# First attention: first columns loaded first, the exponential's table ahead, the last head pair unrolled

**Trace summary.** How to read it: one execution, slowest core, us unless ns; L and a number is a source line. 1 busy time by engine, 2 the same in 40 slices (tenths; PEclk the granted TensorE clock), 3 DMA queues, 4 the chain that set the end, 5 groups by cost and what they waited for, 6 DMA issues and landing times. The chain is left out here.

```text
span 2792.4 us, 58552 instructions
## 1 busy us (share of the span) xinstructions
PE 2507.9 (90%) x23290; PEld 1396.3 (50%) x23290; DVE 2211.9 (79%) x2739; ACT 1664.0 (60%) x2583; POOL 284.0 (10%) x319
## 2 busy tenths in 40 slices
PE   6999999499999999999999968659898989879878
PEld 2444444255545555555566635224443734666665
DVE  7999999588888988889888761389999526875885
ACT  3011111299999999999999800345554331886652
POOL 0000000000000000000000000177776210000000
PEclk9999999699999999999999979859999999779867
DMA  5142320510110101010101030599999420000003
GB/s 186 51 147 95 136 88 30 140 63 13 37 35 14 45 7 42 7 42 7 45 4 45 9 127 1 139 403 409 402 405 380 158 80 1 6 2 2 2 2 121
DMA packets 89946, 274.12 MB, mean 98 GB/s; under 512 B 11648, under 2 KB 35472, under 8 KB 85536
## 3 DMA queue, kind: packets, MB, share of 16 engines
q0 software_dynamic: 41760, 151.55, 13.8%
q1 hardware_dynamic: 34440, 97.91, 11.6%
q10 hardware_dynamic: 13504, 21.11, 2.2%
HBM read 232.10 MB, written 38.42 MB: 97 GB/s over the span
## 5 line engine op out<-in xcount | busy, mean ns | idle before, releaser
L988 ACT ACTIVATE att_exp<-att_scores,att_affine_now 128x1368 f32<-128x1368 f32 x771 | 1034.9, 1401 | 13.2 <-PE att_scores L919 12.4
L919 PE MATMUL att_scores<-att_q_stack,att_k_stack 128*32 128x456 f16 x9276 | 820.7, 359 | 26.9 <-DMA att_k_stack<-unit_parts 17.9
L953 PE MATMUL att_pv<-att_exp,att_v_stack 128*32 128x456 f32 x4608 | 773.9, 548 | 0.4 <-issue 0.4
L1050 DVE TENSOR_TENSOR att_exp_sum<-att_exp_sum,att_exp 128x1368 f32<-128x1368 f32 x384 | 607.9, 1583 | 20.0 <-ACT att_exp L988 2.4
L919 PEld LDWEIGHTS att_scores<-att_q_stack,att_k_stack 128*32 128x32 f16 x9276 | 347.1, 96 | 398.0 <-ACT att_exp L988 206.5
L933 PE MATMUL att_pv<-att_exp_sum,att_pick 128*32 128x456 f32 x1158 | 539.6, 548 | 0.0
L402 PE MATMUL conv_pm<-conv_points,conv_w_points 128*128 128x504 f32 (+2 forms) x928 | 396.4, 587 | 0.7 <-ACT conv_stage L492 0.7
L1046 DVE TENSOR_TENSOR att_exp_sum<-att_exp 128x1368 f32<-128x1368 f32 x192 | 303.9, 1583 | 113.5 <-ACT att_exp L988 113.4
L1654 POOL DMA_INDIRECT dcn_gathered<-corner_table,corners_index x288 | 270.4, 939 | 161.4 <-issue 64.7
L402 PEld LDWEIGHTS conv_pm<-conv_points,conv_w_points 128*128 128x128 f32 x928 | 174.7, 190 | 222.4 <-issue 220.8
L1709 DVE SCALAR_TENSOR_TENSOR dcn_ps_v<-dcn_gathered,corners_weight,dcn_ps_v 128x256 f32<-128x256 f32 x576 | 238.4, 481 | 33.9 <-ACT dcn_ps_v L1666 33.9
(11 more groups left out here) (247 smaller groups left out, 2621.6 us busy)
## 6 DMA issues: line engine op xcount, KB each, us to landing
conv_w_even<-in_w_v SPq DMA_DIRECT2D x12, 960.0 KB, 5.3
att_q_stack<-unit_parts SPq DMA_DIRECT2D x36, 256.0 KB, 6.1
att_k_stack<-unit_parts SPq DMA_DIRECT2D x36, 256.0 KB, 7.0
unit_parts<-conv_stage ACTq DMA_DIRECT2D x8, 1024.0 KB, 4.0
corner_table<-off_x_turned SPq DMA_DIRECT2D x32, 256.0 KB, 4.0
conv_w_odd<-in_w_v SPq DMA_DIRECT2D x12, 640.0 KB, 6.5
conv_w_even<-in_w_k SPq DMA_DIRECT2D x12, 384.0 KB, 3.2
att_v_stack<-v_turned SPq DMA_DIRECT2D x9, 512.0 KB, 10.6
```

Of the source, the lines that this page charges most:

```text
L919: mm = pe.matmul(sc[k:k + HD, mt % 2, c, 0:QC], ks[:, s, mt * P + k:mt * P + k + HD], qs[:, s, BEGIN[nb] + c * QC:BEGIN[nb] + (c + 1) * QC ...
L953: mm = pe.matmul(pv[c * HD:(c + 1) * HD, slot, 0:QC], vs[s][:, mt, :], e[:, mt % R, c, :], start=mt == 0, stop=mt == MT - 1)
L988: act.activation(e[:, mt % R, :, :], sc[:, mt % 2, :, 0:QC], ACT.Exp, scale=rate, bias=cur[:, slot, 1:2]).then_inc(exped, 1)
L1050: dve.tensor_tensor(t, t, e[:, at + k, :, :], ALU.add).then_inc(added, 1)
```

**Timings so far.**

| what | value |
|---|---|
| time, median of 3 | 2793.14 us (2792.87 to 2794.56) |
| profiled execution, its own time | 2794.21 us |
| span of that execution | 2792.4 us |
| TensorE (PE) busy | 2507.9 us, 90% of the span |
| VectorE (DVE) busy | 2211.9 us, 79% |
| ScalarE (ACT) busy | 1664.0 us, 60% |
| exponentials of this attention (L988), ACT | 1034.9 us busy in 771 instructions |
| scores (L919), PE | first at 546.4 us, last at 1598.0 us |
| mean granted TensorE clock | 0.924 |

**Reference program.**

```python
q, k = (l2n(q), l2n(k))
attn = jnp.einsum('bhnc,bhmc->bhnm', q, k) * temperature
attn = jax.nn.softmax(attn, axis=-1)
o = jnp.einsum('bhnm,bhmc->bhnc', attn, v)
```

**Modification.** The first head's q and k are loaded in two steps: 1368 columns of q and 1024 of k in eight transfers with a semaphore of their own, then the rest of the columns in eight more. TensorE makes its first five tiles of scores after the first step and waits for the second one before it goes on. ScalarE does an exponential of one column before its first group. TensorE's loop covers three pairs of heads, and the last pair is written out behind it; its last group makes no scores past tile 31. The three exponentials and the extra load of head 0 are gone.

```diff
--- before.py
+++ after.py
@@ -813,6 +813,8 @@
 BEGIN = tuple(min(nb * NB, PX - NB) for nb in range(NNB))
 NG = HEADS * NNB
 SCORE_RANGE = 60.0
+Q_FIRST = PARTS * QC
+K_FIRST = 8 * P
 MT = PX // P
 
 def attention(nc, parts_dram, vt_dram, temp_dram, o_dram, sum_dram, ahead):
@@ -850,6 +852,7 @@
         temp_loaded = n.sem("temp_loaded")
         tstep = n.sem("temp_step")
         loaded = [n.sem(f"stack_loaded{i}") for i in range(2)]
+        begun = n.sem("first_columns_loaded")
         ahead_loaded = n.sem("ahead_loaded")
         v_loaded = [n.sem(f"v_loaded{i}") for i in range(2)]
         scored = n.sem("scored")
@@ -875,12 +878,14 @@
             def _(sp):
                 sp.dma_start(temp[:, :], temp_dram).then_inc(temp_loaded, 16)
 
-                def load(head, s):
+                def load_columns(head, s, q_columns, k_columns, sem):
                     at = head * HD
                     for i, (a, b) in enumerate(((0, 0), (0, 1), (1, 0), (1, 1))):
                         part = slice(i * HD, (i + 1) * HD)
-                        sp.dma_start(qs[part, s, :], parts_dram[0, a, ds(at, HD), :]).then_inc(loaded[s], 16)
-                        sp.dma_start(ks[part, s, :], parts_dram[1, b, ds(at, HD), :]).then_inc(loaded[s], 16)
+                        sp.dma_start(qs[part, s, q_columns], parts_dram[0, a, ds(at, HD), q_columns]).then_inc(sem, 16)
+                        sp.dma_start(ks[part, s, k_columns], parts_dram[1, b, ds(at, HD), k_columns]).then_inc(sem, 16)
+
+                def load_v(head, s):
                     sp.dma_start(vs[s][:, :, :].rearrange("p m c -> p (m c)"),
                                  vt_dram[ds(head, 1), :, :].rearrange("h p n -> (h p) n")).then_inc(v_loaded[s], 16)
 
@@ -892,7 +897,13 @@
                     sp.dma_start(sum_dram[ds(head, 1), nb, :, :].rearrange("h c n -> (h c) n"),
                                  out[PARTS * HD:PARTS * HD + PARTS, slot, :]).then_inc(stored[slot], 16)
 
-                load(0, 0)
+                def load(head, s):
+                    load_columns(head, s, slice(0, PX), slice(0, PX), loaded[s])
+                    load_v(head, s)
+
+                load_columns(0, 0, slice(0, Q_FIRST), slice(0, K_FIRST), begun)
+                load_columns(0, 0, slice(Q_FIRST, PX), slice(K_FIRST, PX), loaded[0])
+                load_v(0, 0)
                 load(1, 1)
                 load_ahead(sp, ahead, ahead_loaded)
                 with sp.Fori(0, HEADS // 2 - 1) as hp:
@@ -903,11 +914,6 @@
                 for s in range(2):
                     for nb in range(NNB):
                         store(HEADS - 2 + s, nb, (s * NNB + nb) % 2)
-                    if s == 0:
-
-                        load(0, 0)
-                sp.wait_ge(loaded[0], 16 * LOADS * (HEADS // 2 + 1))
-                sp.wait_ge(v_loaded[0], 16 * (HEADS // 2 + 1))
                 sp.wait_ge(ahead_loaded, 16 * len(ahead))
                 for s in range(2):
                     sp.wait_ge(stored[s], 16 * STORES * (NG // 2))
@@ -933,19 +939,19 @@
                     pe.matmul(pv[PARTS * HD:P, slot, 0:QC], pick[:, c, :], four[:, i % TS, c, :],
                               start=i == 0 and c == 0, stop=i == FOURS - 1 and c == PARTS - 1).then_inc(totaled, 1)
 
-                def tiles(g, s, nb, s_next, nb_next, next_loaded=None):
+                def tiles(g, s, nb, s_next, nb_next, next_loaded=None, last=False):
 
 
                     slot = (s * NNB + nb) % 2
                     for mt in range(MT):
-                        ahead = mt + LAG
+                        ahead = min(mt + LAG, MT) if last else mt + LAG
                         if ahead == MT and next_loaded is not None:
                             pe.wait_ge(loaded[s_next], next_loaded)
 
-                        pe.wait_ge(exped, g * MT + (ahead - 1))
+                        pe.wait_ge(exped, g * MT + (max(ahead - 1, mt + 1)))
                         if ahead < MT:
                             scores(s, nb, ahead)
-                        else:
+                        elif not last:
                             scores(s_next, nb_next, ahead - MT)
                         if mt == 0:
                             pe.wait_ge(pv_free, g + 1)
@@ -961,13 +967,15 @@
 
                 pe.wait_ge(tstep, CLEARED)
                 pe.wait_ge(added, 1)
-                pe.wait_ge(loaded[0], 16 * LOADS)
+                pe.wait_ge(begun, 16 * LOADS)
                 for mt in range(LAG):
                     if mt >= 2:
                         pe.wait_ge(exped, mt - 1)
                     scores(0, 0, mt)
+                pe.wait_ge(loaded[0], 16 * LOADS)
                 pe.matmul(pv[PARTS * HD:P, 1, 0:QC], pick[:, 0, :], four[:, TS - 1, 0, :], start=True, stop=False)
-                with pe.Fori(0, HEADS // 2) as hp:
+
+                def pair(hp, last):
                     for s in range(2):
                         for nb in range(NNB):
                             g = hp * (2 * NNB) + (s * NNB + nb)
@@ -975,8 +983,14 @@
                                 pe.wait_ge(v_loaded[s], hp * 16 + 16)
                             if nb < NNB - 1:
                                 tiles(g, s, nb, s, nb + 1)
+                            elif last and s == 1:
+                                tiles(g, s, nb, s, nb, last=True)
                             else:
                                 tiles(g, s, nb, 1 - s, 0, (hp + (1 + s)) * (16 * LOADS))
+
+                with pe.Fori(0, HEADS // 2 - 1) as hp:
+                    pair(hp, False)
+                pair(HEADS // 2 - 1, True)
                 for c in range(PARTS):
                     total(NG - 1, 1, FOURS - 1, c)
 
@@ -999,17 +1013,12 @@
                         exp(g, slot, mt)
 
                 act.wait_ge(tstep, 5)
+                act.activation(spare[:, 2:3], shift[:, 0:1], ACT.Exp)
                 body(0, 0)
                 body(1, 1)
                 with act.Fori(0, NG // 2 - 1) as i:
                     for s in range(2):
                         body(i * 2 + (2 + s), s)
-
-                for mt in range(LAG - 2):
-                    act.wait_ge(scored, NG * MT + mt + 1)
-                    act.wait_ge(summed, NG * MT + mt + 1 - R)
-                    act.wait_ge(added, NG * FOURS * ADDS + adds_until(mt) - R // FOUR * ADDS)
-                    exp(NG, 0, mt)
 
             @block.vector
             def _(dve):
```

**After the run.** Change in run time: -0.56%.

The kernel takes 2777.46 us (median of 6 runs, 2775.49 to 2784.05), where the kernel before takes 2793.85 us (6 runs, 2792.67 to 2796.18) on the same chips. The ratio is 0.9944, 95% interval 0.9931 to 0.9957: faster by 12.0 to 19.3 us. The profiled execution of after took 2779.94 us, with a span of 2778.1 us (before: 2794.21 and 2792.4).

The account below looks back on a forecast made before the run. The prediction took ScalarE's exponentials to bound the kernel where the change acts. Its terms, 5.5 (start) + 3.2 (loop return) + 3.3 (end) = 12.0 us won, gave 2781.1 us, range 2776.5 to 2786.0.

Parts of the forecast that it names:

- The first columns: Start of the attention: 0.61 MB land near 539.5 us, bounded by eight issues of 0.46 us; first exponential near 541.
- The start: First tiles of the attention: sixth exponential near 550.6 us instead of 557.28, keeping 5.5 us (may keep 3 to 7).
- The second deduction: Behind the sixth exponential: TensorE at its low clock makes one or two slow tiles, leaving 5.5 us kept.
- What bounds the sixth exponential: Sixth tile: it needs the remaining columns and v, 2.6 MB in all, landing near 549 us.
- The third return of the loop: TensorE's loop near 1341 us: the unrolled last pair makes the return a fall through, saving 3.2 us (0 to 3.5).
- strongest way to slower: Unrolled last pair: code run once stalls TensorE at each of six groups, 3.3 us each; about 2804 us; slower 0.03.
- The other two returns: Middle of the attention: each return of TensorE's loop costs ScalarE 3 to 4 us; no saving counted for these.
- The end: End of the attention: without unread scores, three sums follow VectorE's last; copy starts near 1597.0 us, saving 3.3 us.

**Why the forecast was right in sum, and where its steps were off.**

The forecast was 2781.1 us (12.0 us won, range 2776.5 to 2786.0), from three terms: 5.5 us at the start, 3.2 us for one return of TensorE's loop, 3.3 us at the end. Measured were 2777.46 us and a ratio of 0.9944 (0.9931 to 0.9957), 12.0 to 19.3 us won.

The main cause of the outcome is the earlier start of the exponentials. ScalarE is busy 99.88 of 100 us in this stage, so what it starts earlier it ends earlier: the first exponential moved from 549.07 to 540.99 us, the sixth from 557.28 to 549.23, and with this part of the change alone the last copy of the attention came 7.30 us earlier and the median time fell by 5.7 us. Most of it is the split load: without the exponential's table loaded ahead it moved the sixth exponential from 557.28 to 550.32. The rest comes from TensorE's loop returns (3.23 us for the one that was removed) and from the end (2.35 us).

- **The first columns.** Forecast: 0.61 MB of q and k land near 539.5 us, bounded by the issue of eight transfers, and the first exponential starts near 541. Measured: first matmul at 539.55, first exponential at 540.99. This held.
- **The start was mis-sized: 5.5 us forecast, 8.05 measured,** outside the 3 to 7 us that the forecast allowed it. The forecast put the sixth exponential at 550.6 us, with TensorE still at its low clock, and took off another 1.2 us for slow tiles behind it. After the change the granted clock was 0.93 in the mean from 548 to 552, the sixth tile's scores took 0.82 us and not 1.33, and the sixth exponential started at 549.23. The second deduction, for slow tiles behind the sixth, had no row to stand on: in the profile of the kernel before 192 exponentials run without a wait from 557.28 on. With the split load alone the clock was 0.50 until 550, and from the sixth exponential at 550.32 on 192 of them ran without a wait as well. In none of the profiles was TensorE still at its low clock behind the sixth exponential, so what slow tiles there would cost isn't shown.
- **What bounds the sixth exponential.** Forecast: the rest of q and k, and v, near 549. With the new start alone the trace shows TensorE's wait on v, ending at 548.66. With v loaded right behind the first columns the wait before the sixth exponential was still 1.02 us instead of 1.16, as TensorE at its low clock is slow in its own work. So v is one of two bounds that lie close together.
- **The third return of the loop.** Forecast 3.2 us, by the rows at 1341 (2.33 + 0.90) and by the loop's exit, which shows no wait. With the last pair alone written out the wait was gone and no other came; with all pairs written out all of them were gone, and the last copy came another 6.42 us earlier than with the whole change. This held, and with it fell the forecast's strongest way to slower, stalls in code that runs for the first time. The Trainium skill's page "Runtime: NRT & Kernel Launch", in "Instruction fetch mechanics", says that a taken branch whose target isn't in the current window of code forces a fetch before execution goes on, and that straight code is fetched ahead. The traces agree in that waits stand at the returns alone; which instruction was late isn't in them.
- **The other two returns.** The forecast left them at what they were. They cost 8.04 us before and 5.88 after, so 2.16 us of the profiled difference come from them. In the other kernels with both of them they cost 7.55, 6.67, 6.63, 7.64 and 8.02 us, the last in a kernel that is the changed one with only the end put back, and has the same loop. So no run shows that the change makes a return cheaper, and the 2.16 us can't be put down to it; each of these kernels has one profile. Without them the parts sum to 13.4 us. The medians differ by 16.4 us and the interval of 12.0 to 19.3 holds both; the 3.0 us between them are assigned to no step. The stages behind the attention, with the same code everywhere, scatter by 8.3 us between the profiles (1188.7 to 1197.0 us).
- **The end was mis-sized: 3.3 us forecast, 2.35 measured.** The forecast let three sums follow VectorE's last one, 0.38 us apart and the last 0.55 long (1.3 us), and placed the copy 1.55 us behind that sum. It took one record for one matmul. The trace before has 1158 records of this line for 579 matmuls (24 groups x 8 x 3, and three more in the first group), and 4608 records for the 24 x 32 x 3 = 2304 products with v: a matmul on f32 operands makes two. Three such matmuls are six records and take 5 x 0.38 + 0.55 = 2.45 us, and 2.57 were measured up to the copy. Putting the scores past the end back brought the 4.9 us of before back.

So one term was 2.55 us too small and one 0.95 too large, which partly cancel. That the sum came as near to the measured time as it did, 3.6 us off, is in part luck: the two misses had opposite signs.

**What to carry to other kernels.**

Where one engine is full for a whole stage, look at its timeline merged over the stage: all that can be won without making it faster is in the few rows with a wait, and each is worth its own length. A large first load is best cut so that the first tiles need little of it. Count records against the program before pricing a matmul from them, and compare a wait over several executions before crediting a change with its size.

**What the runs showed of the hardware.**

- A return of TensorE's loop, with a body of some 3,000 matmuls, cost ScalarE 2.7 to 4.2 us each time: 17 returns in seven profiled executions, 3.5 us in the mean. TensorE itself sat idle 2.0 to 2.6 us before it went on, in the returns of the kernels before and after. In the five kernels that have the last pair written out no wait of ScalarE stands at its entry or within it.
- TensorE's clock rose from 0.50 to 1.00 at different times behind the same first matmuls: near 543 us with every pair written out, before 544 with the start alone, near 546 with the scores past the end put back, near 548.5 in the whole change, near 550 with the split load alone. The first four have the same code there; the last lacks only the exponential's table loaded ahead. The sixth tile's scores took 0.76 us with the start alone and over 1.66 us with the split load alone.
- Each matmul on f32 operands stands in the trace as two records (4608 for 2304 products with v), each matmul on f16 operands as one (9276 for the 9276 of the scores in the kernel before).
- The loads at the start, all from one queue, ran at 201 to 277 GB/s in stretches of 4 us between 540 and 556, with the DMA engines busy throughout (share 0.98 to 1.06).
